# P times V as one float32 matmul in place of three float16 products

**Profile.** How to read it: one execution, slowest core, us unless ns; L and a number is a source line. 1 busy time by engine, 2 the same in 40 slices (tenths; PEclk the granted TensorE clock), 3 DMA queues, 4 the chain that set the end, 5 groups by cost and what they waited for, 6 DMA issues and landing times.

```text
span 3130.2 us, 65429 instructions
## 1 busy us (share of the span) xinstructions
PE 2569.0 (82%) x21830; PEld 1369.2 (44%) x21830; DVE 2241.2 (72%) x3795; ACT 1767.9 (56%) x2525; POOL 1738.3 (56%) x998
## 2 busy tenths in 40 slices
PE   4778888888888988888888888988888888888874
PEld 0344444444444444444444444444444444444442
DVE  6677777777777677777776777776777777677754
ACT  2656566556555555556555555555555556555661
POOL 0456566555556555556555656555656555656562
PEclk9789898898889899888988888898888889888887
DMA  5421121122112122111122111122112122111110
GB/s 171 113 62 41 36 48 41 42 52 52 32 42 50 34 52 53 32 46 43 37 53 52 33 45 48 33 52 53 32 46 48 32 52 52 33 45 48 25 25 7
DMA packets 132451, 147.85 MB, mean 47 GB/s; under 512 B 16624, under 2 KB 115696, under 8 KB 130800
## 3 DMA queue, kind: packets, MB, share of 16 engines
q1 hardware_dynamic: 132080, 143.06, 18.0%
HBM read 33.69 MB, written 8.39 MB: 13 GB/s over the span
## 4 chain that ended last, share of the span: by engine, by line
PE 39%; issue 33%; DVE 16%; POOL 8%; ACT 3%; POOLq 0%; DVEq 0%; DMA 0%; SPq 0%; ACTq 0%
PE psS L944 4%; PE psA L922 4%; PE psS L945 4%; PE psC L1091 4%; DVE neg_max L619 3%; POOL hb L506 3%; DVE hb L725 3%; POOL P_hl L517 2%; PE psO L965 2%; PE psA L874 2%; PE psC L1061 2%; PE psO L967 2%; PE psO L966 2%; PE psA L875 2%; PE psA L876 2%
## 5 line engine op out<-in xcount | busy, mean ns | idle before, releaser
L517 POOL TENSOR_TENSOR P_hl<-P,P_hl 128x1024 f16<-128x1024 f32 x512 | 1130.1, 2208 | 1127.5 <-ACT P_hl L829 1087.5
L819 ACT ACTIVATE P<-psS,shift 128x512 f32<-128x512 f32 x1024 | 705.0, 689 | 711.9 <-PE psS L945 702.0
L619 DVE TENSOR_REDUCE neg_max<-psA 128x1 f16<-128x512 f32 x1024 | 684.4, 685 | 90.0 <-PE psA L922 74.4
L922 PE MATMUL psA<-qk 64*128 64x512 f16 x1024 | 398.3, 425 | 284.2 <-DVE neg_max L619 181.5
L829 ACT CAST P_hl<-P 128x1024 f16<-128x1024 f32 x512 | 535.4, 1046 | 43.1 <-ACT P L819 5.5
L965 PE MATMUL psO<-v_hi,P_hl 128*128 128x65 f16 x4096 | 540.2, 206 | 0.0
L967 PE MATMUL psO<-v_hi,P_hl 128*128 128x65 f16 x4096 | 533.8, 204 | 0.0
L966 PE MATMUL psO<-v_lo,P_hl 128*128 128x64 f16 x4096 | 533.7, 203 | 0.0
L965 PEld LDWEIGHTS psO<-v_hi,P_hl 128*128 128x128 f16 x4096 | 416.9, 105 | 153.7 <-issue 58.6
L944 PE MATMUL psS<-q,k 128*128 128x512 f16 x1024 | 440.9, 431 | 51.9 <-issue 50.4
L966 PEld LDWEIGHTS psO<-v_lo,P_hl 128*128 128x128 f16 x4096 | 416.8, 106 | 119.0 <-issue 47.6
(11 more groups left out here) (149 smaller groups left out, 4049.4 us busy)
## 6 DMA issues: line engine op xcount, KB each, us to landing
k<-qk SPq DMA_DIRECT2D x384, 128.0 KB, 2.4
q<-qk SPq DMA_DIRECT2D x384, 128.0 KB, 2.4
xt<-in_x SPq DMA_DIRECT2D x32, 256.0 KB, 2.7
ct<-in_ctx SPq DMA_DIRECT2D x32, 256.0 KB, 2.8
out_y<-z SPq DMA_DIRECT2D x32, 256.0 KB, 2.0
hb<-in_w_gateT SPq DMA_DIRECT2D x4, 1024.0 KB, 6.4
hb<-in_w_upT SPq DMA_DIRECT2D x3, 1024.0 KB, 4.8
hb<-in_w_downT SPq DMA_DIRECT2D x3, 1024.0 KB, 5.0
```

Of the source, the lines that this page charges most:

```text
L517: G.tensor_tensor(P_hl[:, h % 2, 1, part, :], P[:, c % 2, :].rearrange("p (t i) -> p t i", t=2), P_hl[:, h % 2, 0, part, :], ALU.subtract) ...
L619: V.tensor_reduce(neg_max[:, h, it:it + 1], psA[:, u % A_BANKS, :], AX.X, ALU.max, negate=True).then_inc(a_free, 1)
L819: S.activation(P[:, c % 2, (jt % 2) * N:(jt % 2 + 1) * N], psS[:, u % S_BANKS, :], ACT.Exp, bias=shift[:]).then_inc(p_done, 1)
L922: mm(out, qk[rows, 0, h // 2, 128 * it:128 * it + 128], qk[rows, 2, h // 2, :], start=True, stop=True).then_inc(a_filled, 1)
```

**Timings so far.**

- time, median of 3 (lowest to highest): 3133.9 us (3129.24 to 3138.55)
- profiled execution, span: 3130.2 us
- PE busy / weight loads: 2569.0 us (82%) / 1369.2 us (44%)
- DVE (VectorE) / ACT (ScalarE) / POOL (GpSimd) busy: 2241.2 / 1767.9 / 1738.3 us
- mean granted clock of TensorE: 0.871
- low half of P on POOL (L517): 512 of 2208 ns, 1130.1 us
- cast of P on ACT (L829): 512 of 1046 ns, 535.4 us
- low half of V on DVE (L611): 128 of 691 ns, 88.5 us
- the three products on PE (L965 to L967): 3 x 4096 matmuls

**Reference program.**

```python
x = x + tanh(g_xattn[0]) * xattn(layernorm(x), ctx, Wq, Wkv, Wout, bout)
x = x + tanh(g_ffn[0]) * ffn(layernorm(x), w_gate, w_up, w_down)
# xattn: q = Wq x; k, v = split(Wkv ctx); per head of 64:
sim = einsum('bhdi,bhdj->bhij', q, k)
attn = softmax(sim, axis=-1)
out = einsum('bhij,bhdj->bhid', attn, v)      # then Wout out + bout
# ffn: h_bitlinear(silu(h_bitlinear(x, w_gate)) * h_bitlinear(x, w_up), w_down)
# h_bitlinear(x, w) = act_quant(fwht(x)) @ weight_quant(w).T
```

**Change tried.** P stays in float32, in a buffer of two heads, and the matmul reads it directly; V is copied from PSUM to float32 by ScalarE, which now frees the PSUM bank itself (its own semaphore). The casts of P, the subtractions for P and V, the tiles `P_hl`, `v_hi` and `v_lo` and their semaphores go. ScalarE's exponential now waits until the product has read the buffer two heads back.

```diff
-        v_hi = sb("v_hi", [128, 2, NT, H, D + 1], F16)
-        v_lo = sb("v_lo", [128, 2, NT, H, D], F16)
+        v32 = sb("v32", [128, 2, NT, H, D + 1], F32)
...
-        P = sb("P", [128, 2, 2 * N], F32)
-        P_hl = sb("P_hl", [128, 2, 2, NT, N], F16)
+        P = sb("P", [128, 2, NT, N], F32)
...
-                G.tensor_tensor(P_hl[:, h % 2, 1, part, :], P[:, c % 2, :].rearrange("p (t i) -> p t i", t=2),
-                                P_hl[:, h % 2, 0, part, :], ALU.subtract).then_inc(p_lo, 1)
...
+                if tile[0] == "v":
+                    return
                 u = A_ORDER.index(tile)
-                at(dve, a_split_hi, 3 * NT, n, projected(u))
+                at(dve, a_split_hi, 2 * NT, n, projected(u))
...
+                if name == "v":
+                    S.copy(v32[:, par, i, :, 0:D],
+                           psA[:, u % A_BANKS, :].rearrange("p (h d) -> p h d", h=H)).then_inc(v_free, 1)
+                    return
...
-                    at(act, p_lo, S_USES // 2, n, c - 1)
-                S.activation(P[:, c % 2, (jt % 2) * N:(jt % 2 + 1) * N], psS[:, u % S_BANKS, :], ACT.Exp,
+                    p_read(act, n, h, jt + 1)
+                S.activation(P[:, h % 2, jt, :], psS[:, u % S_BANKS, :], ACT.Exp,
                              bias=shift[:]).then_inc(p_done, 1)
...
-                    S.copy(P_hl[:, h % 2, 0, jt - 1:jt + 1, :],
-                           P[:, c % 2, :].rearrange("p (t i) -> p t i", t=2)).then_inc(p_hi, 1)
...
-                if jt % 2 == 0:
-
-                    at(pe, p_lo, S_USES // 2, n, (h * NT + jt) // 2 + 1)
+                at(pe, p_done, S_USES, n, h * NT + jt + 1)
...
                 for it in range(NT):
                     out = psO[:, use % 2, it * (D + 1):(it + 1) * (D + 1)]
-                    hi, lo = (P_hl[:, h % 2, half, jt, 128 * it:128 * it + 128] for half in range(2))
-                    mm(out, hi, v_hi[:, par, jt, h, :], start=False, stop=False)
-                    mm(out[:, 0:D], hi, v_lo[:, par, jt, h, :], start=False, stop=False)
-                    last = mm(out, lo, v_hi[:, par, jt, h, :], start=False,
+                    last = mm(out, P[:, h % 2, jt, 128 * it:128 * it + 128], v32[:, par, jt, h, :], start=False,
                               stop=jt == NT - 1 and it == NT - 1)
```

More of the change, by code:

```diff
@@ L143, in gated_cross_attention_and_bitlinear_ffn @@
         a_free = sem("a_free")
+        v_free = sem("v_free")
         heads_in, max_in = [sem("heads_in_0"), sem("heads_in_1")], [sem("max_in_0"), sem("max_in_1")]
@@ L147, in gated_cross_attention_and_bitlinear_ffn @@
         p_done = sem("p_done")
-        p_hi, p_lo = sem("p_hi"), sem("p_lo")
         p_used = sem("p_used")
@@ L234, in a_use, with a_free_count, at_freed @@
             return A_ORDER.index((name, i))
+        A_FREES = sum(name != "v" for name, _ in A_ORDER)
+        def a_free_count(u):
+            own = A_ORDER[u][0] == "v"
+            count = sum((name == "v") == own for name, _ in A_ORDER[:u + 1])
+            return (v_free, NT, count) if own else (a_free, A_FREES, count)
+        def at_freed(eng, n, u):
+            s, per, count = a_free_count(u)
+            at(eng, s, per, n, count)
         LAST_PROJECTION = max(u for u, (name, _) in enumerate(A_ORDER) if name in "qkv")
@@ L275, in gated_cross_attention_and_bitlinear_ffn @@
         PLAN[17].append((1, "a_heads", 0))
-        for k in range(TICKS):
-            PLAN[k].append((0, "b_p", (k // NT, k % NT)))
         for k, name in ((28, "a_stat"), (29, "a_rstd"), (30, "a_norm"), (31, "a_lo")):
@@ L359, in projected @@
         def projected(u):
-            return sum(name in "qkv" for name, _ in A_ORDER[:u + 1])
+            return sum(name in "qk" for name, _ in A_ORDER[:u + 1])
         def halves_of(tile, par):
             name, i = tile
-            if name == "v":
-                return v_hi[:, par, i, :, 0:D], v_lo[:, par, i, :, :]
             part = 0 if name == "q" else 2
             return qk[:, part, i, :], qk[:, part + 1, i, :]
-        def shaped_as(dst, bank):
-            return bank if len(dst.shape) == 2 else bank.rearrange("p (h d) -> p h d", h=H)
         block = cm.enter_context(nc.Block())
-        attn_raw = P[:, :, :].rearrange("p a b -> p (a b)")
+        attn_raw = P[:, 0, :, :].rearrange("p a b -> p (a b)")
         raw = [hb[:, 0, :], hb[:, 1, :], hT[:, :, :].rearrange("p a f -> p (a f)").bitcast(F32)]
@@ L421, in a_heads @@
             def a_heads(n, par, g):
-                at(sp, a_free, A_USES, n, a_use("k", 2 * g + 1) + 1)
+                at_freed(sp, n, a_use("k", 2 * g + 1))
                 sp.sem_inc(passed, 1)
@@ L435, in a_maxrow @@
             def a_maxrow(n, par, g):
-                at(sp, a_free, A_USES, n, a_use("row", g) + 1)
+                at_freed(sp, n, a_use("row", g))
                 sp.sem_inc(passed, 1)
@@ L506, in c_fly @@
                 G.tensor_tensor(o[:, :, 1, :], a[:, :, 0, :], a[:, :, 1, :], ALU.subtract).then_inc(fly_p, 1)
-            def b_p(n, par, hj):
-                h, jt = hj
-                if jt % 2 == 0:
[L511 to L516, removed]
-                G.tensor_tensor(P_hl[:, h % 2, 1, part, :], P[:, c % 2, :].rearrange("p (t i) -> p t i", t=2),
-                                P_hl[:, h % 2, 0, part, :], ALU.subtract).then_inc(p_lo, 1)
             pool.wait_ge(tb_done, 1)
-            run(pool, dict(b_p=b_p, a_rstd=a_rstd_, a_lo=a_lo_, b_xb=b_xb, c_rstd=c_rstd_, c_z=c_z, c_fly=c_fly),
-                plan=delayed(("b_p",)))
+            run(pool, dict(a_rstd=a_rstd_, a_lo=a_lo_, b_xb=b_xb, c_rstd=c_rstd_, c_z=c_z, c_fly=c_fly))
         @block.vector
@@ L532, in _ @@
             V.memset(k2[D:D + 1, :, :], 1.0).then_inc(ones_done, 1)
-            V.memset(v_hi[:, :, :, :, D:D + 1].rearrange("p a t h o -> p (a t h) o"), 1.0).then_inc(ones_done, 1)
+            V.memset(v32[:, :, :, :, D:D + 1].rearrange("p a t h o -> p (a t h) o"), 1.0).then_inc(ones_done, 1)
             dve.wait_ge(consts_in, 16 * 5)
@@ L606, in a_proj @@
             def a_proj(n, par, tile):
+                if tile[0] == "v":
+                    return
                 u = A_ORDER.index(tile)
-                at(dve, a_split_hi, 3 * NT, n, projected(u))
+                at(dve, a_split_hi, 2 * NT, n, projected(u))
                 hi, lo = halves_of(tile, par)
-                V.tensor_tensor(lo, shaped_as(lo, psA[:, u % A_BANKS, :]), hi, ALU.subtract).then_inc(a_free, 1)
+                V.tensor_tensor(lo, psA[:, u % A_BANKS, :], hi, ALU.subtract).then_inc(a_free, 1)
             def a_max(n, par, i):
@@ L807, in a_proj @@
                     at(act, o_filled, O_USES, n, o_use("pv", H - 1) + 1 - 2 * O_USES)
+                if name == "v":
+                    S.copy(v32[:, par, i, :, 0:D],
+                           psA[:, u % A_BANKS, :].rearrange("p (h d) -> p h d", h=H)).then_inc(v_free, 1)
+                    return
                 hi, _ = halves_of(tile, par)
-                S.copy(hi, shaped_as(hi, psA[:, u % A_BANKS, :])).then_inc(a_split_hi, 1)
+                S.copy(hi, psA[:, u % A_BANKS, :]).then_inc(a_split_hi, 1)
             def b_s(n, par, hj):
@@ L813, in b_s @@
                 u = h * NT + jt
-                c = u // 2
                 at(act, s_filled, S_USES, n, u + 1)
                 if jt % 2 == 0:
-                    at(act, p_lo, S_USES // 2, n, c - 1)
-                S.activation(P[:, c % 2, (jt % 2) * N:(jt % 2 + 1) * N], psS[:, u % S_BANKS, :], ACT.Exp,
+                    p_read(act, n, h, jt + 1)
+                S.activation(P[:, h % 2, jt, :], psS[:, u % S_BANKS, :], ACT.Exp,
                              bias=shift[:]).then_inc(p_done, 1)
[L822 to L828, removed]
-                    S.copy(P_hl[:, h % 2, 0, jt - 1:jt + 1, :],
-                           P[:, c % 2, :].rearrange("p (t i) -> p t i", t=2)).then_inc(p_hi, 1)
             def b_oT(n, par, p):
@@ L864, in _ @@
             act.wait_ge(attn_w_split, 1)
-            run(act, dict(w_abs=w_abs, a_proj=a_proj, b_s=b_s, b_p=b_p, b_oT=b_oT, c_zT=c_zT, c_had=c_had, c_gate=c_gate, c_hT=c_hT,
+            run(act, dict(w_abs=w_abs, a_proj=a_proj, b_s=b_s, b_oT=b_oT, c_zT=c_zT, c_had=c_had, c_gate=c_gate, c_hT=c_hT,
                           c_had2=c_had2), plan=delayed(("c_had",)))
@@ L892, in a_bank @@
                 off, u = before(use, A_USES, A_BANKS)
-                at(pe, a_free, A_USES, n, off * A_USES + u + 1)
+                at_freed(pe, n + off, u)
                 return psA[:, use % A_BANKS, :]
@@ L916, in a_max @@
                 if i % (2 * NT) == 0:
-                    at(pe, a_split_hi, 3 * NT, n, projected(a_use("k", h // 2)))
+                    at(pe, a_split_hi, 2 * NT, n, projected(a_use("k", h // 2)))
                 rows = slice(D * (h % 2), D * (h % 2) + D)
@@ L927, in a_maxrow @@
                 a_bank(n, use)
-                at(pe, a_free, A_USES, n, a_use("max", (g + 1) * HALF - 1) + 1)
```

(6 more changed lines are left out.)

**Estimate beforehand.** TensorE was taken to bound most of a batch, Vector and GpSimd the butterflies and norm. Of 12 us dearer product per batch, 4 are absorbed and 4 given back, leaving 4 on 32 batches, some 130 us: 3260 us, 3050 to 3430.

**Effect.** The edit cost 9.7% of the run time.

| | before | after |
|---|---|---|
| time, median (lowest to highest) | 3134.28 us (3129.24 to 3138.55) | 3449.94 us (3412.62 to 3469.26) |
| ratio, 95% interval | | 1.0971 (1.0912 to 1.103) |
| profiled execution, span | 3130.2 us | 3409.9 us |
| PE busy / not busy | 2569.0 / 561.2 us | 3141.4 / 268.5 us |
| mean granted clock of TensorE | 0.871 | 0.848 |

What follows compares the result with a forecast made beforehand.

Steps and rivals of the forecast that it cites:

- What the freed engines return: GpSimd and VectorE, freed of subtractions in the butterflies and the split of V, give back about 4 us per batch.
- a VectorE that is disturbed less: In the butterflies: with subtractions gone VectorE is disturbed less, one reason for the freed engines' 4 us per batch.
- The price of the product: On TensorE's path: four float32 products take 0.60 to 0.98 us per key tile against 0.36, likeliest 12 us more per batch.
- Idle time and a steadier clock absorb 4 us per batch: On TensorE: 16 us of idle time and the steadier clock absorb about 4 of the product's 12 us per batch.
- The other side: On TensorE: loads hide behind passes, a tile costs 0.45 us, 3 us more per batch against 6 back, 3040 us; faster 0.24.

**Why the prediction was right on the direction and wrong on the size.**

The main cause of the slowdown is the float32 product, and the larger part of its cost is TensorE's clock. With three float16 products in its place (of the high halves alone) the changed kernel took 2999.8 us, so the float32 product costs 450 us; the freed engines give back 134 us, and 316 us are left. Of the 450 us, 170 go with the dearer tile and 280 with the lower clock. The float32 product takes 0.84 us per key tile at 2.4 GHz. With float16 matmuls in its place that take nearly as long (28 per tile, 0.85 us) the kernel took 3169.4 us at a mean granted clock of 0.942; with the float32 matmuls it took 3449.9 us at 0.848. The whole sum, from measured times:

| step | time | difference |
|---|---|---|
| kernel before, tile 0.36 us, clock 0.871 | 3134 us | |
| casts and subtractions gone, three float16 products, tile 0.37 us, clock 0.882 | 2999.8 us | -134 us |
| the same with seven products, tile 0.85 us, clock 0.942 | 3169.4 us | +170 us |
| the change, float32, tile 0.84 us, clock 0.848 | 3449.9 us | +280 us |

The time at the low clock is enough for the last step. A mean of 0.848 over a span of 3409.9 us means 2 x 0.152 x 3409.9 = 1037 us at 0.5; 0.942 over 3169.4 us means 368 us. If TensorE has work throughout, half of the 669 us between them is lost, 334 us by this estimate, against 280 measured. VectorE's and GpSimd's butterflies and ScalarE's exponential take the same time in both kernels, within 4 ns of each. The split holds along these kernels only: against the kernel before, the mean clock fell from 0.871 to 0.848 and no further, some 230 us more at the low clock, of which half, 115 us, is the most that can have been lost. The rest of the 280 us is clock that the busier TensorE was given with the float16 matmuls and not with the float32 ones. Float32 with 128 instead of 65 moving columns shows it from the other side: the tile rose to 0.89 us, the clock to 0.956, and the time fell to 3249.7 us. That is 80 us above the kernel with seven float16 products, and most of that is the dearer tile (0.04 x 1024 = 41 us) and the longer zeroing matmul (27 us, an estimate).

Point by point:

- *What the freed engines return, 4 us per batch:* right. They returned 134 us over 32 batches with float16 products, and 151 us with float32 (3601.1 us with the old casts and subtractions still running, 3449.9 us without). One of the reasons given, a VectorE that is disturbed less, held only in places. Its step that rounds the 128x2048 tile to float16 for quantising went from 2468 to 1286 ns (32 of them), but its butterflies went from 2369 to 2726 ns (128 of them), and of the 91.9 us that its busy time fell, 88.5 are the subtraction for V itself. GpSimd's butterflies went from 2875 to 2403 ns.
- *The price of the product, 0.60 to 0.98 us per tile, likeliest 12 us per batch:* the tile was inside, at 0.84 us, and 0.48 us more on 32 tiles is 15.4 us per batch at the full clock. The term was 3.4 us per batch too small, some 110 us over 32 batches. The Trainium skill ("FP8 and Floating Point Precision", TensorE Precision Notes) gives true float32 four passes. The trace shows two records per float32 matmul and no passes, so no run here settles their number.
- *Idle time and a steadier clock absorb 4 us per batch:* this is the step that failed in its mechanism. The tile's price adds 1024 x 0.48 us, some 490 us of work, and 450 us of it showed in the time: 1.3 us per batch were absorbed, and some 86 us of the forecast are missing here. With the price above, and 6 us more from the freed engines, that makes up the 190 us between the forecast and the measured time. With the seven float16 products 4 us would have been too small: of the same work only 170 us showed, and the clock rose from 0.882 to 0.942. With the float32 product it was 0.848, below the 0.871 of the kernel before. The forecast took a busier TensorE for a steadier clock; TensorE was busy for 92% instead of 82% of the span and its clock was lower. The idle time did shrink, from 561.2 to 268.5 us, so half the step held.
- *The other side, loads that hide behind the columns at 0.45 us per tile, a price that no row of the trace gave:* the runs point the other way. A float32 matmul is two recorded steps of weight load and columns. With 33 columns a step took 0.101 us, with 65 it took 0.105 us and with 128 it took 0.111 us, so the columns hide. That the weight load is what they hide behind is what is left, and no run changed the load.

The profile shows how the clock is lost. TensorE waits for VectorE and GpSimd in the butterflies (5.83 of 8 us busy), the clock falls to 0.50, and in the change it was still 0.50 in the two windows after that in which TensorE was shown as busy for 8.00 of 8 us. The kernel with seven float16 products was back at 1.00 in the window after its fall. The Trainium skill ("TensorE: Matmul & The Clock Gate", What's actually happening) says that the gate follows how busy TensorE has been. By that rule the fall at the butterflies agrees with the trace, 5.83 of 8 us busy ahead of it; the two windows at 0.50 with TensorE shown as busy for 8.00 of 8 us do not, and there the trace decides.

What stays open is what exactly the chip counts; the runs give the clock of each kernel and no more.

**What to carry to other kernels.**

Price a replacement matmul at both clocks and ask which clock the new stream will be granted: here a stream of weight loads with few columns behind them looked busy and kept the low clock for whole windows after a stall. Compare the granted clock before the busy share, and test it by changing the columns that move at the same weights. Here columns were almost free in a float32 matmul: 63 that nobody reads took the changed kernel from 3449.9 to 3249.7 us, still more than the 3134 us of the float16 products.

**What the runs showed of the hardware that was not expected.**

- With float32, less work made the kernel slower and more made it faster: 33, 65 and 128 columns per float32 matmul took 3589.4, 3449.9 and 3249.7 us, at mean clocks of 0.802, 0.848 and 0.956.
- The step of a float32 weight load with its columns hardly depends on them: 0.101, 0.105 and 0.111 us at 2.4 GHz.
- The change's own time scattered more than before's, 3412.62 to 3469.26 us against 3129.24 to 3138.55 us. The seven float16 products, whose clock came back quickly, stayed within 3167.75 to 3171.46 us.
